# A gated delta-rule mixer with the value projection inside the recurrence banks, and a new order of products, scans and copies

**Profile.** How to read it: one execution, slowest core, us unless ns; L and a number is a source line. 1 busy time by engine, 2 the same in 40 slices (tenths; PEclk the granted TensorE clock), 3 DMA queues, 4 the chain that set the end, 5 groups by cost and what they waited for, 6 DMA issues and landing times. The chain is left out here.

```text
span 2634.6 us, 53367 instructions
## 1 busy us (share of the span) xinstructions
PE 2305.8 (88%) x18493; PEld 2181.9 (83%) x18493; DVE 1913.9 (73%) x5034; ACT 1325.2 (50%) x3500; POOL 984.5 (37%) x1072
## 2 busy tenths in 40 slices
PE   3589999999999999999999998733899999999998
PEld 2488888888888888888888888723899999999997
DVE  2478888888888888888888888669945555555543
ACT  2336555556555555555555555232444544544543
POOL 2223333333333334333343343232354444444443
PEclk7789999999999999899999999866999999999999
DMA  1022122122122112212212212121223323323222
GB/s 55 13 39 43 41 48 42 41 48 43 41 42 47 42 40 49 44 37 50 41 39 51 40 40 47 30 92 52 33 49 73 78 45 75 78 42 77 46 41 29
DMA packets 346618, 125.59 MB, mean 48 GB/s; under 512 B 280928, under 2 KB 339760, under 8 KB 346224
## 3 DMA queue, kind: packets, MB, share of 16 engines
q1 hardware_dynamic: 321264, 88.48, 15.0%
q0 software_dynamic: 25088, 33.70, 7.9%
HBM read 54.69 MB, written 33.88 MB: 34 GB/s over the span
## 5 line engine op out<-in xcount | busy, mean ns | idle before, releaser
L1629 POOL DMA_INDIRECT out_dram<-ys,row_col x128 | 213.2, 1666 | 395.3 <-DVE ys L1356 375.4
L1069 PE MATMUL gram<-mk,k_diag 128*128 128x96 f32 (+2 forms) x2048 | 269.3, 296 | 49.2 <-DMA k_diag<-k_pair 49.2
L1069 PEld LDWEIGHTS gram<-mk,k_diag 128*128 128x128 f32 x2048 | 262.2, 211 | 56.5 <-DMA k_diag<-k_pair 56.5
L1020 PEld LDWEIGHTS rec_banks<-ap,d_diag 128*128 128x128 f32 x2048 | 233.8, 192 | 75.1 <-issue 74.7
L1497 PE MATMUL bank<-w_hi,act_hi 128*128 128x256 f32 x1024 | 288.2, 281 | 0.0
L1499 PE MATMUL bank<-w_hi,act_lo 128*128 128x256 f32 x1024 | 288.1, 281 | 0.0
L1498 PE MATMUL bank<-w_lo,act_hi 128*128 128x256 f32 x1024 | 288.0, 281 | 0.0
L1020 PE MATMUL rec_banks<-ap,d_diag 128*128 128x96 f32 x2048 | 241.7, 276 | 52.3 <-DVE d_diag L816 52.3
L1328 DVE TENSOR_TENSOR act_lo<-act_full,act_hi 128x512 fp32r<-128x512 f32 x256 | 173.4, 689 | 111.6 <-ACT act_hi L1452 110.8
L960 PE MATMUL rec_banks<-mk,s_diag 128*128 128x96 f32 x2048 | 238.9, 275 | 1.6 <-DVE s_diag L243 1.6
L960 PEld LDWEIGHTS rec_banks<-mk,s_diag 128*128 128x128 f32 x2048 | 235.1, 193 | 1.7 <-issue 1.7
(11 more groups left out here) (257 smaller groups left out, 6703.6 us busy)
## 6 DMA issues: line engine op xcount, KB each, us to landing
k_diag<-k_pair SPq DMA_DIRECT2D x256, 64.0 KB, 2.3
t_diag<-t_pair SPq DMA_DIRECT2D x128, 128.0 KB, 3.6
w_raw<-in_L_ffn_w_dram SPq DMA_DIRECT2D x16, 1024.0 KB
x<-in_L_attn_x_dram SPq DMA_DIRECT2D x64, 128.0 KB
xr<-in_L_attn_x_dram SPq DMA_DIRECT2D x64, 128.0 KB
out_dram<-x SPq DMA_DIRECT2D x64, 128.0 KB
h_rows<-h SPq DMA_DIRECT2D x64, 128.0 KB
tok<-h_rows,row_col POOLq DMA_INDIRECT x128, 2.8
```

The source lines that it names most:

```text
L1020: ins = pe.matmul(twice(h_, j), d_diag[:, u].rearrange("p g i -> p (g i)"), repeated(moving), start=False, stop=True, skip_group_check=True)
L1069: ins = pe.matmul(window(gram, u, U), k_diag2[:, kc_ % 2, u].rearrange("p g i -> p (g i)"), window(keys, u, U), start=True, stop=True)
L1629: pool.indirect_dma_start(out_rows, bass.IndirectOffsetOnAxis(ap=row_col[:, t, pair:pair + 1], axis=0), ys[:, q % RING, i, :], None, compu ...
```

**Old kernel.**

| what | value |
|---|---|
| time, median of 3 | 2631.51 us |
| profiled execution, its own time | 2636.3 us |
| span of the profiled execution | 2634.6 us |
| TensorE matmuls busy | 2305.8 us (88%) |
| VectorE busy | 1913.9 us (73%) |
| ScalarE busy | 1325.2 us (50%) |
| GpSimd busy | 984.5 us (37%) |
| mean granted clock, share of full speed | 0.952 |

**Reference program.**

```python
h = layernorm(x) * (1 + ca) + sa                       # modulation by the condition
q, k, v = l2norm(h @ Wq) / 4, l2norm(h @ Wk), h @ Wv   # norms by head
alpha = exp(-exp(A_log) * softplus(h @ Walpha + dt_bias))
beta = sigmoid(h @ Wbeta)
# for each token t, batch and head:
state = alpha_t * state
delta = beta_t * (v_t - state @ k_t)
state = state + outer(delta, k_t)
o_t = state @ q_t
# then
x = x + ga * (rmsnorm(o) * rms_w * silu(h @ Wgate)) @ Wout
h = layernorm(x) * (1 + cb) + sb
x = x + gb * experts(h)      # 8 experts, each takes its top 129 of 512 tokens
```

**Change tried.** The value projection no longer has a bank of its own with a copy to memory: its weights are negated at setup, and its products open the accumulation groups in the recurrence banks, where the read products add to them. VectorE's subtraction falls away; the right-hand side is made straight from the bank with a negated beta. The transposed activations are kept for 8 chunks for this. On TensorE the small projection (z) comes ahead of q, k and the gate, the norm product ahead of the deltas, the mean square of the output between the two halves of the deltas, and the transposes of h2 ahead of the add products. VectorE scales keys and queries ahead of spreading delta, spreads it half by half with decay steps between, and starts the scans when alpha is copied. ScalarE and GpSimd are reordered too.

```diff
# VectorE
                             for h_ in range(2):
                                 wait(v, "read_mm", *half(r, h_))
-                                wait(v, "vcopy_done", r)
                                 wait(v, "beta_copied", r)
-                                wait(v, "rpair_done", *half(r - 1, h_))
-                                v.tensor_tensor(out=rhs_f[:, units(h_)], in0=v4[:, kr, units(h_)], in1=banked(h_, KST),
-                                                op=ALU.subtract).then_inc(M["rhsf_done"], 1)
-                            for h_ in range(2):
-                                wait(v, "rhsf_done", *half(r, h_))
                                 wait(v, "rturn_done", *half(r - 1, h_))
                                 v.tensor_tensor(out=r_pair[:, units(h_)],
-                                                in0=bcast(rhs_f[:, units(h_)].unsqueeze(2), [P, HU, 2, C]),
+                                                in0=bcast(banked(h_, KST).unsqueeze(2), [P, HU, 2, C]),
...
-                        if act_on(r):
-                            for h_ in range(2):
-                                wait(v, "delta_mm", *half(r, h_))
-                                wait(v, "add_mm", *half(r - 1, h_))
-                                v.tensor_tensor(out=d_diag[:, units(h_)], ...
                         if act_on(c):
                             wait(v, "inv_done", c)
...
-                        rows_and_decays(1, 0, EARLY_DECAY, DECAY - 3)
+                        spread_delta(0)
+                        rows_and_decays(1, 0, EARLY_DECAY, MID_DECAY, rest=False)
+                        spread_delta(1)
+                        rows_and_decays(1, MID_DECAY - EARLY_DECAY, MID_DECAY, DECAY - 3)
...
-                            wait(v, "beta_copied", c)
+                            wait(v, "alpha0_done", c)
+                            wait(v, "start0_done", c)
                             for name in ("ap_done", "dk_done", "gi_done", "gq_done"):
                                 wait(v, name, c - 4)
                             v.tensor_tensor_scan(dec4[:, kc_].rearrange("p u i -> p (u i)"),
# TensorE
                                 wait(pe, "sum_done", r - 1)
+                                for kc in range(KC):
+                                    pe.matmul(banked(h_, KST), w_in["v"][:, kc, h_ * P:(h_ + 1) * P],
+                                              hT8[:, r % 8, kc, :].rearrange("p (b i) -> p b i", i=C),
+                                              start=(kc == 0), stop=False, skip_group_check=True)
                                 wait(pe, "sdiag_done", *half(r - 1, h_))
...
-                            for m, name in enumerate("qkvg"):
+                            (z products here)
+                            for m, name in enumerate("qkg"):
...
+                        if act_on(c):
+                            wait(pe, "sq_done", c)
+                            wait(pe, "beta_copied", c - 1)
+                            pe.matmul(tbank[:, :], head_ones[:], sqk[:]...).then_inc(M["ss_done"], 1)
                         (deltas of half 0)
+                            if h_ == 0 and act_on(o):
+                                (the mean square product, ms_done)
                         (deltas of half 1)
+                        if act_on(e):
+                            (the transposes of h2, h2t_mm)
                         (add products)
# GpSimd: og of chunk o ahead of hmul and h of chunk n
# ScalarE: order behind the square of q and k
-  expz, gate exp, gate ln, gate exp, copy of v, layernorm chain to xn, ln and inverse of the norms, k_pair, rms
+  expz, gate exp, ln and inverse of the norms, gate ln, gate exp, k_pair, rms, layernorm chain to xn, copy of h2T
```

More of the change, by code:

```diff
@@ L119, in program @@
             h = mb("h", [P, E])
-            hT2 = mb("hT2", [P, 2, KC, P])
+            hT8 = mb("hT8", [P, 8, KC, P])
             sqk = mb("sqk", [P, 4, P])
@@ L125, in program @@
             head_side = mb("head_side", [P, 2])
+            neg_side = mb("neg_side", [P, 2])
             pair_mask = mb("pair_mask", [P, HP // 2])
@@ L130, in program @@
             k_diag2 = mb("k_diag2", [P, 2, U, HP, C])
-            v4 = mb("v4", [P, 4, U, C])
             gate8 = mb("gate8", [P, 8, HG, P])
@@ L155, in program @@
             os = mb("os", [P, U, C])
-            rhs_f = mb("rhs_f", [P, U, C])
             r_pair = mb("r_pair", [P, U, 2, C])
@@ L193, in program @@
             M = sems("shift neg_shift shift2 neg_shift2 stats_done mean_done ln_rstd rstd_done xn_done hmul_done h_done xt_done hT_done "
-                     "proj_done z_done sq_done vcopy_done gate_e gate_l gate_s gate_done ss_done lnss_done "
+                     "qk_done proj_done z_done sq_done gate_e gate_l gate_s gate_done ss_done lnss_done "
                      "inv_done k_done q_done decay_steps expz_done alpha_done beta_done ab_done "
@@ L197, in program @@
                      "kpair_done kturn_done ktok_done dk_done gram_done ap_done lanes_steps t_done "
-                     "read_mm rhsf_done rpair_done rturn_done rhs_done delta_mm ddiag_done "
+                     "read_mm rpair_done rturn_done rhs_done delta_mm ddiag_done "
                      "add_mm sum_done spair_done sturn_done sdiag_done osq_done ms_done lnms_done rms_done "
@@ L257, in program @@
             ROWS = (((10, 13), (1, 1)), ((13, C - 1), (1, 6)), ((C, C), (6, 10)))
-            EARLY_DECAY = 9
+            EARLY_DECAY = 8
+            MID_DECAY = 10
             LANES = 2 + 2 * (C - 2)
@@ L264, in program @@
             COND_VEC = SILU_VEC + 2 * KC
-            SETUP_VEC = COND_VEC + 12
+            SETUP_VEC = COND_VEC + 14
             with nc.Block() as block:
@@ L385, in step @@
                                 .then_inc(M["og1_done"], 1)
+                        if act_on(o):
+                            wait(pool, "rms_done", o)
+                            wait(pool, "og1_done", o)
+                            wait(pool, "y_done", o - 2)
+                            pool.tensor_tensor(out=og[:, ko % 2].rearrange("p g t -> p (g t)"), in0=o_r[:, 1, :],
+                                               in1=o_r[:, 0, :], op=ALU.mult).then_inc(M["og_done"], 1)
                         if act_on(n):
@@ L393, in step @@
                                 .then_inc(M["h_done"], 1)
[L394 to L399, removed]
                         if act_on(o):
@@ L450, in _, with pair @@
                                             [zbank, qkbank, vgbank][m][:, :], ACT.Copy))
-                    def pair(dst, src):
+                    def pair(dst, src, side=head_side):
                         for s in range(2):
-                            ins = act.activation(dst[:, :, s, :], src, ACT.Copy, scale=head_side[:, s:s + 1])
+                            ins = act.activation(dst[:, :, s, :], src, ACT.Copy, scale=side[:, s:s + 1])
                         return ins
@@ L469, in step @@
                         if act_on(c):
-                            wait(act, "proj_done", c)
+                            wait(act, "qk_done", c)
                             wait(act, "inv_done", c - 1)
@@ L477, in step @@
                         if act_on(c):
+                            wait(act, "proj_done", c)
                             wait(act, "gate_done", c - 1)
@@ L481, in step @@
                                 .then_inc(M["gate_e"], 1)
-                            wait(act, "gate_e", c)
-                            act.activation(sig[:, 1, :], sig[:, 0, :], ACT.Ln, bias=one[:]).then_inc(M["gate_l"], 1)
-                            wait(act, "gate_l", c)
-                            act.activation(sig[:, 2, :], sig[:, 1, :], ACT.Exp, scale=-1.0, bias=zero[:]) \
-                                .then_inc(M["gate_s"], 1)
[L487 to L490, removed]
-                        if act_on(n):
-                            wait(act, "mean_done", n)
-                            wait(act, "xn_done", n - 1)
-                            act.activation(rstd[:, 1:2], mv[:, 1:2], ACT.Ln, bias=eps_ln[:]).then_inc(M["ln_rstd"], 1)
-                            wait(act, "ln_rstd", n)
-                            act.activation(rstd[:, 0:1], rstd[:, 1:2], ACT.Exp, scale=-0.5, bias=zero[:]) \
-                                .then_inc(M["rstd_done"], 1)
-                            wait(act, "rstd_done", n)
-                            act.activation(rstd[:, 2:3], mv[:, 0:1], ACT.Copy, scale=rstd[:, 0:1]) \
-                                .then_inc(M["shift"], 1)
-                            wait(act, "shift", n)
-                            act.activation(rstd[:, 3:4], rstd[:, 2:3], ACT.Copy, scale=-1.0).then_inc(M["neg_shift"], 1)
-                            wait(act, "neg_shift", n)
-                            wait(act, "h_done", n - 1)
-                            act.activation(xn[:], x4[:, k, :], ACT.Identity, scale=rstd[:, 0:1], bias=rstd[:, 3:4]) \
```

(111 more changed lines are left out.)

3 lines of the change are left out of this document (removed).

**Estimate beforehand.** The prediction took TensorE to bound the recurrence and expected closed gaps to cut a step from 24.80 to about 23.45 us, 86 us over 64 chunks, 83 after fill and drain, giving 2548 us, range 2515 to 2605.

**Effect.** Faster: a run takes 3.4% less time than it did.

The kernel after takes 2542.28 us (median of 4 runs, 2539.39 to 2546.27), the kernel before 2631.36 us in the same comparison: ratio 0.9656, 95% interval 0.9632 to 0.968, so about 90 us faster. The profiled execution has a span of 2544.6 us.

A forecast was written before the change was run, and what follows sets the result against it.

The forecast's parts named there:

- TensorE sets the time, and its 22.8 us a step stay: In the recurrence, TensorE sets the time; a 24.80 us step holds about 22.8 us of matmuls, which the change keeps.
- The gaps ahead of the gram products and the output products close: TensorE's waits for the key-diagonal DMA (0.44 us a step) and GpSimd's gated output (0.31) should mostly close.
- The add's gap shrinks, as the right-hand side, decays and delta come earlier: TensorE's wait for the spread delta at the add products, 0.89 us a step before, was expected to shrink.
- About 0.9 us of the 1.63 us that VectorE waits ahead of the scans goes: VectorE waits 1.63 us a step for the copy of beta ahead of the scans; about 0.9 should go.
- VectorE loses the subtraction: VectorE drops a 0.25 us subtraction on each half (23.7 us in 96), helping the right-hand side come earlier.
- The sum: Of 2.0 us of TensorE gaps a step, 1.35 go; over 64 chunks 86 us, 83 after fill and drain.
- The feared case: Spread of delta waits for a late inverse norm; add gap grows to 2.9 us, about 2670 us; slower given 0.07.

**Why the time was right and its reasons were not.**

**The cause.** Before, a step of the recurrence was a closed ring over VectorE, ScalarE, the DMA and TensorE: scans, right-hand side and decays on VectorE, then the gate, the copy of v, the layernorm and the inverse norm on ScalarE, key scaling, pair copies, the DMA that fills the key diagonal, gram products and transposes on TensorE, copies of alpha and beta, scans. The profile shows each link waiting for the one ahead of it, and their durations make the step, 24.77 us. The change shortens the ring in two places. One is the key path: norm product ahead of the deltas, inverse norm early on ScalarE, key scaling ahead of the spread. With that order put back the changed kernel took 2604.87 us in place of 2542.28, 62.6 us more; a late h and longer operations on VectorE are part of it, and how large a part isn't known. The other is the moved value projection, which takes a subtraction out of VectorE's stretch and a copy out of ScalarE's: alone it brought 56.5 us (2576.94 against 2633.41). The subtraction put back without use, with TensorE's work as it was, cost 24.6 of them; the copy cost 8.5, not quite clear of the noise. The new order without the projection brought 58.7 us. The two gains, 115 us if added, come to 90 together. Past that VectorE's own list, 21.6 us busy in a step of 23.7, is the likely limit: more TensorE work cost nothing there, and no run shortened VectorE's list by itself.

**TensorE sets the time, and its 22.8 us a step stay.** Wrong. 0.9 us more TensorE work a step in the changed kernel left the time where it was (2539.32 us), and only shortened TensorE's wait at the add products, from 60.3 us to 18.5 in 1,200 us. In the old order with the projection moved, two subtractions more on VectorE cost 24.6 us, so TensorE wasn't the whole limit there either. Nor did the busy time stay: in the profiles from 400 to 1600 us it is 23.0 us a step before and 22.2 after, for the same products. In these rows a matmul in front of a gap counts as busy for its whole length, where one in a stream is overlapped by the next. Before, the last transpose ahead of the output products took 0.28 us from its start to where the gap began, the output products 1.13, the router products 0.51; after, with no gap behind them, each gave way to the next after 0.11, 0.87 and 0.36. Three gaps of 0.34, 0.36 and 0.39 us thus cost another 0.58 us that counts as busy. The profile models where a matmul ends, but starts alone say the same: these three stretches, from start to start, became 1.67 us shorter, of which 1.09 were idle. The Trainium skill, Perfetto Trace Analysis, section Identifying the Most-Contended Engine, says that matmul busy share is not a good measure of how close TensorE is to its roofline, and names the busy share of weight loads as a better one. The trace agrees: 92% busy before was no floor, and by weight loads TensorE stood at 85%, under VectorE's 86%, and after the change at 89%, under VectorE's 91%.

**The gaps ahead of the gram products and the output products close.** Right, by 21.2 to 0.3 us and by 15.1 us to none in 1,200 us, and each worth more than its idle time. A third gap that the prediction didn't name, 18.2 us ahead of the transposes of h, closed with them.

**The add's gap shrinks, as the right-hand side, decays and delta come earlier.** Wrong for the gap: it grew from 0.89 to 1.19 us a step. The right-hand side was done 4.4 us behind the start of the scans in place of 5.4, but the spread of delta began 10.6 us behind it in both. VectorE scales keys and queries ahead of spreading delta, TensorE reaches the add earlier, and it waits there for VectorE.

**About 0.9 us of the 1.63 us that VectorE waits ahead of the scans goes.** All of it went, 78.0 us to 0.4. The scans no longer wait for the copy of beta, and the ring that delivers alpha is shorter.

**VectorE loses the subtraction.** It was counted as one of several helps to the right-hand side, in a kernel thought to be bound by TensorE. In fact it lay in the ring: 24.6 us when put back in the old order with the projection moved. In the new order the whole projection was worth 32.4 us, about half of it by steps that no fall of TensorE's clock touches (23.87 against 23.61 us, 16 us over 63 steps).

**The sum.** The forecast was that a step loses 1.35 us, all of it TensorE's gaps, and that the fill costs a little. A step lost 1.23 us (77.5 us over 63 steps), but by other terms: the gaps shrank by only 0.5 us a step, 2.0 to 1.5, since the add's gap grew and waits of 6.3 us for the right-hand side and 5.5 us for the square of q and k came up in 1,200 us; TensorE's busy time, taken as fixed, fell by 0.8. And the fill gave 13.9 us: the first add starts at 140.5 us in place of 154.4; why, was not looked into. So the time came out within 6 us of 2548 because errors cancelled, which is luck. The clock played in too: it was at 1.2 GHz for 65 us of the recurrence before and for 41 us after, which no term foresaw; steps that this doesn't touch lost 1.10 us.

**The feared case,** that the spread of delta would wait for the inverse norm, did not come: VectorE's wait for it went from 14.7 us to nothing listed, as ScalarE now makes it ahead of the rest of the gate and of the layernorm.

**Open.** 23 of the 56.5 us of the moved projection are in neither instruction that was put back alone. About 10 of them go with TensorE's clock, which was at 1.2 GHz for 65 us of the recurrence before and for 31 us with the projection moved; the other 13 may lie in the two together, as each alone is partly hidden behind the other's path, but no run put both back. What sets off the falls of the clock wasn't tried. What each of the reorderings outside the key path brings was not tried.

**What to carry to other kernels.**

In a pipeline over engines with lists in order, write out one step from the timelines as a chain and see whether it closes with each link waiting for the last, in every step; if it does, a small instruction of any engine in it (a copy of 0.36 us, a subtraction of 0.25 us on each half) can cost in every step, and two shortenings don't add once another list takes over. Before calling an engine the limit, give it more work in its gap: if the time stays, it isn't. In these profiles the end of the work ahead of a gap on TensorE counts as busy, and closing the gap gave back more than the idle time showed. And compare steps with the same granted clock: a mean of 0.99 hid more than 30 of 1,200 us at half speed.

**What was not expected of the hardware.**

VectorE's busy time per step didn't fall (21.5 us before, 21.6 after) though 0.49 us of subtraction left it. Some of its small operations became several times longer, while others, as the right-hand side, became shorter. VectorE's lines before and after, 400 to 1600 us (busy, mean ns, idle before):

```profile
L780 DVE TENSOR_TENSOR rhs<-r_turn 128x128 f32<-128x128 f32 x96 | 45.7, 514 | 0.0
...
L802 DVE SCALAR_TENSOR_TENSOR w<-z 128x16 f32<-128x16 f32 x47 | 13.8, 293 | 1.6
```

```profile
L879 DVE TENSOR_TENSOR_SCAN gam<-alpha,start 128x256 f32<-128x256 f32 x49 | 44.8, 914 | 0.0
...
L784 DVE TENSOR_TENSOR rhs<-r_turn 128x128 f32<-128x128 f32 x102 | 34.7, 379 | 0.0
L806 DVE SCALAR_TENSOR_TENSOR w<-z 128x16 f32<-128x16 f32 x48 | 34.5, 719 | 1.6
```

The gam scan took 666 ns on average before, and the addition of `den` (L699) 168 ns before and 414 after. In the timelines after, the long ones end with an operation of GpSimd; VectorE, then GpSimd:

```profile
820.73 1.03 DVE L806 SCALAR_TENSOR_TENSOR w<-z 128x16 f32<-128x16 f32 x1
821.69 0.16 DVE L809 TENSOR_SCALAR w<-z 128x16 f32<-128x16 f32 x1
...
822.48 0.70 DVE L699 TENSOR_SCALAR den<-u 128x16 f32<-128x16 f32 x1
```

```profile
820.44 1.30 POOL L372 TENSOR_TENSOR mk<-gam,mk 128x512 f32<-128x512 f32 x1
...
822.31 0.84 POOL L383 TENSOR_TENSOR o_r<-os,gate 128x256 f32<-128x256 f32 x1
```

An operation on 16 elements a partition took 1.03 us and ended at 821.76, with GpSimd's product (821.74); the next took 0.16. It has two inputs in SBUF. The addition of `den`, with one input in SBUF, took 0.70 us and ended at 823.18, with another product of GpSimd (823.15). The Trainium skill, GPSIMD Engine Reference, section Key points, says that GpSimd shares its SBUF interfaces with VectorE and contends with instructions that have two SBUF inputs or are in a 2-port perf mode; the first of these rows agrees, and in which mode the addition ran no row shows. How much of VectorE's list this holds was not tried by a run.
